# Cross attention: scores per head from 64 rows, each head in its own PSUM bank

### What does this kernel compute?

```python
def _attention(x, ctx, wq, wk, wv, wo, bo):      # HEADS = 20, DHEAD = 64, SCALE = 64 ** -0.5
    B, N, _ = x.shape                            # 2, 512
    M = ctx.shape[1]                             # 154
    q = (x @ wq).reshape(B, N, HEADS, DHEAD).transpose(0, 2, 1, 3)
    k = (ctx @ wk).reshape(B, M, HEADS, DHEAD).transpose(0, 2, 1, 3)
    v = (ctx @ wv).reshape(B, M, HEADS, DHEAD).transpose(0, 2, 1, 3)
    sim = jnp.einsum('bhid,bhjd->bhij', q, k) * SCALE
    attn = jax.nn.softmax(sim, axis=-1)
    out = jnp.einsum('bhij,bhjd->bhid', attn, v)
    out = out.transpose(0, 2, 1, 3).reshape(B, N, INNER)
    return out @ wo + bo
```

### Which lines change?

The three full-height matmuls of a query tile become six: for each of the three products of high and low parts, one over rows 0 to 63 for head 0 and one over rows 64 to 127 for head 1, each of 154 columns. Head h writes bank h, and the two query tiles of a step lie side by side in it. So TensorE waits for all exponentials of the previous step before the first tile, VectorE for the scores of both tiles before its first maximum, and ScalarE for both maxima before its first exponential.

```diff
@@ exps2 (ScalarE)
+                reach(act, r["m"], i * 8 + 2 * k + 2)
                 for j in range(2):
-                    reach(act, r["m"], i * 8 + 2 * k + j + 1)
                     for h in range(2):
-                        ins = act.activation(P2[:, k % 2, 2 * j + h, 0:T], bank[j][:, h * T:(h + 1) * T],
+                        ins = act.activation(P2[:, k % 2, 2 * j + h, 0:T], bank[h][:, j * T:(j + 1) * T],
@@ max2 (VectorE)
+                reach(dve, r["s"], i * 8 + 2 * k + 2)
                 for j in range(2):
-                    reach(dve, r["s"], i * 8 + 2 * k + j + 1)
-                    dve.tensor_reduce(nmax2[:, k % 2, 2 * j:2 * j + 2],
-                                      bank[j][:, 0:2 * T].rearrange("p (h t) -> p h t", h=2),
+                    dve.tensor_reduce(nmax2[:, k % 2, 2 * j:2 * j + 2], bank01[:, :, j * T:(j + 1) * T],
                                       AX.X, ALU.max, negate=True).then_inc(r["m"], 1)
@@ scores2 (TensorE)
+                reach(pe, r["p"], i * 8 + 2 * k)
                 for j in range(2):
-                    reach(pe, r["p"], i * 8 + 2 * k + j - 1)
-                    o, t = bank[j][:, 0:2 * T], 2 * half + j
+                    t = 2 * half + j
                     cols = slice(t * P, (t + 1) * P)
-                    pe.matmul(o, q2H[:, b, cols], k2H[:, b, :, :], start=True, stop=False)
-                    pe.matmul(o, q2H[:, b, cols], k2L[:, b, :, :], start=False, stop=False)
-                    pe.matmul(o, q2L[:, b, cols], k2H[:, b, :, :], start=False, stop=True).then_inc(r["s"], 1)
+                    for n, (queries, keys) in enumerate(((q2H, k2H), (q2H, k2L), (q2L, k2H))):
+                        for h in range(2):
+                            d = slice(64 * h, 64 * h + 64)
+                            ins = pe.matmul(bank[h][:, j * T:(j + 1) * T], queries[d, b, cols], keys[d, b, h, :],
+                                            start=(j == 0 and n == 0), stop=(n == 2), skip_group_check=True)
+                    ins.then_inc(r["s"], 1)
```

### What does the profiler show before the change?

The page is one execution under the profiler, slowest core; times in us unless marked ns, Lnnn a source line. Parts: engine busy times, 40 slices in busy tenths (PEclk is TensorE's granted clock), DMA queues, the critical chain, the costliest instruction groups (busy, mean ns, idle before and its releaser), DMA issues.

```text
span 866.8 us, 16860 instructions
## 1 busy us (share of the span) xinstructions
PE 793.9 (92%) x4694; PEld 668.4 (77%) x4694; DVE 651.4 (75%) x1653; ACT 544.2 (63%) x1576; POOL 165.6 (19%) x422
## 2 busy tenths in 40 slices
PE   7989999666999999999999999994799999999778
PEld 6449999444788888888888888873688998988667
DVE  4958888756688888788888788877677777777752
ACT  5269998224787887887887787862454454454421
POOL 4212221130202102020120202013322222222010
PEclk9999999655899999999999999996899999999979
DMA  3200000030000000000000000000000001000001
GB/s 92 30 2 2 2 0 2 0 89 1 1 20 2 20 12 8 20 0 20 2 17 20 0 20 0 4 23 17 1 22 25 26 27 28 21 21 4 1 0 31
DMA packets 29234, 13.69 MB, mean 16 GB/s; under 512 B 7474, under 2 KB 28974, under 8 KB 29198
## 3 DMA queue, kind: packets, MB, share of 16 engines
q1 hardware_dynamic: 29198, 13.26, 6.1%
HBM read 12.58 MB, written 0.66 MB: 15 GB/s over the span
## 4 chain that ended last, share of the span: by engine, by line
PE 83%; DVE 10%; issue 4%; ACT 2%; DMA 1%; POOL 0%; SPq 0%; DVEq 0%; POOLq 0%; ACTq 0%
PE bank L1539 10%; PE bank L1548 8%; PE bank L1400 5%; PE bank L1497 5%; PE bank L1561 4%; PE bank L1563 4%; PE bank L1562 4%; PE bank L1473 2%; PE bank L1475 2%; PE bank L1476 2%; PE bank L1474 2%; PE bank L1390 2%; PE bank L1673 2%; PE bank L1483 2%; PE bank L1629 2%
## 5 line engine op out<-in xcount | busy, mean ns | idle before, releaser
L1118 DVE TENSOR_TENSOR pL<-bank,pH 128x512 fp32r<-128x512 f32 x160 | 110.2, 689 | 25.4 <-ACT pH L592 20.4
L767 ACT ACTIVATE pr<-bank,nmax 128x512 f32<-128x512 f32 x160 | 110.2, 689 | 23.8 <-DVE nmax L1113 21.3
L1113 DVE TENSOR_REDUCE nmax<-bank 128x1 f32<-128x512 f32 x160 | 108.9, 681 | 6.5 <-PE bank L1539 4.3
L824 ACT ACTIVATE P<-bank,nmax 128x154 f32<-128x154 f32 x160 | 60.0, 388 | 84.5 <-DVE nmax L1173 84.5
L592 ACT ACTIVATE pH<-bank 128x512 fp32r<-128x512 f32 x160 | 95.1, 594 | 13.7 <-PE bank L1548 11.7
L1548 PEld LDWEIGHTS bank<-ident,pr 128*128 128x128 f32 x640 | 80.4, 141 | 21.7 <-issue 0.4
L1548 PE MATMUL bank<-ident,pr 128*128 128x128 f32 x640 | 96.7, 274 | 0.0
L1539 PE MATMUL bank<-kS,qS 128*128 128x512 f32 x160 | 74.7, 467 | 5.0 <-DVE qS L1098 3.0
L1561 PE MATMUL bank<-pH,vH 128*128 128x512 f32 x160 | 76.8, 480 | 0.0
L515 POOL COPY rsp<-rden 128x512 f32<-128x512 f32 x40 | 24.5, 613 | 241.4 <-DVE rden L1073 241.4
L1497 PE MATMUL bank<-w_o,oT 128*128 128x160 f32 x320 | 60.6, 313 | 9.7 <-DVE vZ2t L1197 3.9
(11 more groups left out here) (268 smaller groups left out, 2070.2 us busy)
## 6 DMA issues: line engine op xcount, KB each, us to landing
raw_o<-in_L_xattn_a_wo SPq DMA_DIRECT2D x20, 80.0 KB, 1.8
raw_q<-in_L_xattn_a_wq SPq DMA_DIRECT2D x20, 64.0 KB, 1.9
raw_k<-in_L_xattn_a_wk SPq DMA_DIRECT2D x20, 64.0 KB, 1.9
raw_v<-in_L_xattn_a_wv SPq DMA_DIRECT2D x20, 64.0 KB, 1.9
rawt_q<-in_L_xattn_a_wq SPq DMA_DIRECT2D x60, 16.0 KB, 1.7
X<-in_x SPq DMA_DIRECT2D x1, 640.0 KB, 4.5
f1raw<-in_L_xattn_ff_w SPq DMA_DIRECT2D x1, 640.0 KB, 4.6
rawt_k<-in_L_xattn_a_wk SPq DMA_DIRECT2D x10, 64.0 KB, 1.9
```

The source lines that it names most:

```text
L767: act.activation(pr[:, k // 4 % 2, k % 4, :], bank[k % 2], ACT.Exp, bias=nmax[:, k // 4 % 2, k % 4:k % 4 + 1], accum_out=den[:, k // 8 % B ...
L824: ins = act.activation(P2[:, k % 2, 2 * j + h, 0:T], bank[j][:, h * T:(h + 1) * T], ACT.Exp, bias=nmax2[:, k % 2, 2 * j + h:2 * j + h + 1] ...
L1113: dve.tensor_reduce(nmax[:, k // 4 % 2, k % 4:k % 4 + 1], bank[k % 2], AX.X, ALU.max, negate=True)\
L1118: dve.tensor_tensor(pL[:, k % 4, :], bank[2 + k % 2], pH[:, k % 4, :].bitcast(F32), ALU.subtract)\
```

### What were the times without the change?

| what | value |
|---|---|
| time, median of 2 runs | 876.02 us (874.99 to 877.06) |
| the profiled execution, its span | 866.8 us |
| PE (TensorE matmul) busy | 793.9 us, 92% |
| PEld (weight load) busy | 668.4 us, 77% |
| DVE (VectorE) busy | 651.4 us, 75% |
| ACT (ScalarE) busy | 544.2 us, 63% |
| POOL (GpSimd) busy | 165.6 us, 19% |
| score matmuls (L1644), first and last start | 609.3 us, 807.1 us |
| 655 to 775 us: PE, DVE, ACT busy per 40 us | 39.1, 30.4, 19.8 us |

### Did it help?

The kernel now needs 1.8% more time.

The changed kernel takes 887.37 us (median of 2 runs, 882.47 and 892.26) against 876.02 us: a ratio of 1.0184, 95% interval 1.0094 to 1.0275. It is slower, by an amount that the interval does not place firmly on either side of 2%. Single executions of one kernel spread over more than 1% here, with the clock that each was granted, and the ratios leave the slow ones out.

The account below looks back on a forecast made before the run. TensorE was taken to set the pace in the cross attention. Twenty units give +8 us with pairs at 0.133 us, -5 us near 0.1 us; +5 us was put between, 881 us, within 866 to 904 us 8 times in 10.

Parts of the forecast that it names:

- TensorE sets the pace of the stage: Cross attention: TensorE's matmuls follow each other and carry the chain of waits; six score matmuls take 0.86 us a step.
- The two heads' matmuls run at once: Score matmuls: two heads on disjoint rows and different banks run together, thought likely; TensorE gains 0 to 0.4 us a step.
- In the odd step the exponentials come 0.7 us later: Odd steps: joined waits delay the first exponential 0.7 us; 0.28 us is slack, 0.4 us reaches TensorE in each unit.
- pairs at 0.133 us: Score matmuls: each pair of heads takes 0.133 us, as L1613's matmuls of that width do; six pairs take 0.80 us.
- Nothing in even steps: Even steps: VectorE is late anyway, so the joined waits were expected to cost nothing.
- The bad way: Score matmuls: heads run one after another, 1.6 us a step, 0.74 us more; with delayed exponentials, some 914 us.
- +8 us for slow pairs: Cross attention: the total over twenty units if each pair of heads takes 0.133 us.

### Why was the prediction right in its range and its side, and half the size?

The forecast was 881 us, within 866 to 904 us, most likely within 2%; the time was 887.37 us. The step up was put at 5 us and was 11.35 us, some 8 to 24 us by the interval; in the profiled executions the changed stage alone is 14.4 us longer, 212.2 against 197.8 us.

**The main cause: the joined waits delay q2L, and the scores of the next even step wait for q2L.** In the stage two kinds of steps alternate, 20 of each. In an odd step ScalarE makes four exponentials and then copies the high parts of keys and queries; VectorE subtracts them to get k2L and q2L; the scores of the next step read q2L. With both heads' banks shared by two query tiles, the first maximum waits for both tiles' scores and the first exponential for both maxima, so it starts 1.84 us into the step and not 1.24 us. The odd step grew by the same amount, from 4.86 to 5.45 us. Two runs show that this is cause and not company. The kernel before, with the three waits joined and nothing else, took 888.2 us (ratio 1.016, interval 1.0075 to 1.0245), its first exponential and the end of its odd step both 0.82 us later; its stage was 213.5 us long, so that the 64-row matmuls, with all they save and cost, gave back only 1.3 us. And the changed kernel with the two copies moved between the second and third exponential, its waits kept, had its odd step back at 4.72 us, its stage at 199.2 us and a ratio of 1.0066.

Step by step, as the prediction put it:

- *TensorE sets the pace of the stage, so its matmuls carry the time.* Half true. In even steps it does, but for 0.22 us ahead of the output projections, where it waits for VectorE's copy vZ2t in both kernels. At the end of each odd step it already waited for q2L: in the kernel before the scores start at 4.86 us and q2L ends at 4.72 us, and when the copies of high parts were moved ahead of the last two exponentials there, q2L ended at 4.54 us and the scores started at 4.68 us. The chain of waits booked that time to matmuls, and the timeline to "issue".
- *The two heads' matmuls run at once, and the scores then take 0.80 us of a step or less, against 0.86.* Right that they run at once; the saving was 0.12 us a step. The changed kernel starts a pair every 0.11 us; with the same twelve matmuls over all 128 rows, a pair came every 0.22 to 0.23 us and the stage was 19.3 us longer. From the first score matmul to the first transpose it was 0.95 us before and is 0.83 us now; the pairs alone would have saved more, but the first transpose comes 0.20 us behind the last pair. The Trainium skill, "TensorE: Matmul & The Clock Gate", Part 3, says that matmuls of fewer than 128 rows, placed in different tiles of the array, run concurrently in it. The two heads' pace agrees.
- *In the odd step the exponentials come 0.7 us later, 0.28 us of that is slack, 0.4 us reaches TensorE.* This is the step that failed. The delay was 0.60 us, near enough. The slack ahead of the next scores was zero: it was read between k2L and the spreading of the sums, where 0.28 us did stand, but q2L, a link further on the same chain, had none. So the whole 0.59 us went into each repeating odd step, 10.1 us in 17 of them, where 0.4 us in each of 20, or 8 us, had been put down for pairs at 0.133 us and less for faster ones. The first four steps of the stage, while its pipeline fills, grew by 2.2 us more, a term that the prediction did not have.
- *Nothing in even steps, because VectorE is late there.* Missed by 0.13 us a step, 2.3 us in 18 steps, and not through the waits: with the waits alone joined the even step stayed at 5.16 us. The 0.12 us saved on the score block was more than spent on a cost that the prediction left out: the first 64-row matmul comes 0.20 us later behind 128-row ones than a full-height one does (0.74 against 0.54 us from the start of the four projections), and the four transposes behind the block take 0.49 us to the next product, not 0.43 to 0.44.
- *The bad way, heads one after another, 914 us.* It did not come about; the one execution in which each of the twelve score matmuls took all 128 rows, and so ran one after another, took 908.93 us.

So the mechanism that was feared most, serial heads, did not happen, and the one that was underrated decided: 0.4 us a unit at most was charged for the waits, 0.59 us was paid. That the forecast lay on the right side owes something to luck. It leaned on pairs at 0.133 us, and they came every 0.11 us. At that pace its own terms give nearly nothing: each step would gain about 0.2 us (0.86 - 6 x 0.11), so that the even step wins what the odd one loses. (Its +8 us for slow pairs also leaves out the 0.06 us a step that it had just let them gain; with it, the same terms give 5 to 6 us.) Pairs taken too slow made up for part of the slack that was not there and of the passages that had no term.

### What carries over to other kernels?

Before calling a delay slack, follow the delayed result through every reader on its chain, to the last; the first reader's gap says nothing of the next one's. A constant small gap between a producer's end and a consumer's start, step after step, is a sign of a wait, even where the profile writes "issue"; making the producer end sooner tells whether it is one. A change of data layout can join the waits of two tiles. Here that made the first exponential 0.60 to 0.82 us late, and it can be tried alone, by joining the waits in the old kernel, before any matmul is rewritten.

### What did the runs show of the hardware that was not expected?

- Two 64-row matmuls of 154 columns on disjoint rows and in different banks took 0.11 us together, the time that one 128-row matmul of 154 columns took (0.22 to 0.23 us a pair), while the four plain float32 ones of 154 columns that make the keys took 0.53 us in the kernel before, 0.133 us each.
- Passing from 128-row to 64-row matmuls cost 0.20 us on TensorE (0.74 against 0.54 us from the first of the four projections to the first score matmul). Passing back cost some 0.14 us: the first transpose starts 0.20 us behind the last pair and 0.11 us behind the last of the same matmuls over 128 rows, and the four transposes take 0.05 us longer. The block of six pairs is 0.12 us shorter with the first part of the way back counted in, so an even step, with 0.20 and 0.05 us outside of the block, came out 0.13 us longer: here the passages cost more than the packing gave. The Trainium skill, "TensorEngine Tiling (Array Packing)", Tiling Modes, says that changing the tiling mode drains the TensorE; the gap agrees, in that it is there with 64 rows and absent with the same twelve matmuls over 128.
- Not tried: a bank of its own for each head and tile, which would need no joined waits. So it stays open how much of the 0.60 us could be had back without moving the copies.
